# Attention probabilities turned in 32x32 blocks and carried by transfers in place of TensorE transposes

## The chip, the core and the metric

The kernel runs on one core of a Trainium2 chip. A core has TensorE (PE: matmuls, with its weight loads shown as PEld), VectorE (DVE), ScalarE (ACT), GpSimd (POOL), and SyncE (SP), which here only issues transfers (DMA). The engines run side by side, each through its own queue in program order, and meet at semaphores. The metric is the device time of one execution in microseconds (us); lower is better.

## What is computed

One block of a network on 1024 tokens of width 256: half a mixture-of-experts layer, attention, and the second half of the experts. Cut to what matters here:

```python
q = concat([cp @ W_qc, rope(cp @ W_qr)])          # 16 heads, 128 + 64 wide
k = concat([c @ W_kc, rope(x @ W_kr)])
scores = einsum('bhqd,bhkd->bhqk', q, k) / sqrt(192)
scores = where(causal, -inf, scores)
probs = softmax(scores, axis=-1)                  # 1024 x 1024, lower triangle, a head
attn = einsum('bhqk,bhkd->bhqd', probs, v) + io   # io: a small indexed attention
out = attn.transpose(0, 2, 1, 3).reshape(b, s, -1) @ W_o
x = x + 0.5 * ffn(layernorm(x)); x = x + out; x = x + 0.5 * ffn(layernorm(x))
```

All of it is float32. Key and value weights are folded, so that a head has queries and keys of 128 columns and values of 64 columns in the latent space.

## The kernel before

The program has three parts: the first expert layer (to about 100 us), the attention (to about 448 us), and the second expert layer. The attention takes its 16 heads in eight pairs. A pair is 16 units, one for each query tile of 128 rows (`qt`, 0 to 7) and head; a unit covers the `qt + 1` key tiles that the causal mask leaves. The first and the last pair are written out, the six between are a hardware loop. What sets the order is written by hand: each engine has a `body(g)` that goes through the units, and small tables (`LAG`, `PV_AT`, `R_AT`, `Q_NEXT` and others) say at which unit a piece of work stands.

A unit goes through the engines like this. PE makes the scores (L1053 to L1057: three fp32r products of high and low parts from query tile 3 on, plain fp32 products for the first three tiles) into one of two score buffers `S`. DVE adds the causal mask on the diagonal tile (L1434, for `qt` 2 and up; PE adds it by a small product, L1064, for `qt` 0 and 1), and takes the row maximum (L1436). ACT takes the exponential into `probs`, with the row sum (L714). Three units later (`LAG`) PE turns each 128x128 tile of `probs` (L1072) into one of two PSUM buffers `TB`, 72 such transposes a pair; DVE (L1404) and ACT (L587) copy them to `pT0` or `pT1`. From there PE forms probabilities times values (L1090) into the PSUM buffer `C`, query tiles 0 to 3 as one group, 4 to 7 as another; the two heads stand in the two halves of the partitions. DVE takes the reciprocal of the row sums (L1409), POOL widens them (L528), PE turns them (L1080), ACT copies them to `rT`, and DVE multiplies `C` by them into `ctxT` (L1416).

Beside this runs the making of the next pair's queries: five products on PE (L1016 to L1020) into the PSUM buffer `M`, three copies on ACT (L665 to L670), the rotation on POOL (L498 to L501), and the split into high and low parts (ACT L723 and L700, POOL L556 and L536), with the low part of the weights on POOL (L508). In a pair, PE makes two of these at units 0 and 2 for the pair's own second half of the tokens, and two at units 9 and 11 for the next pair's first half. SP issues no transfer in the attention but one at its start and the reload of the expert weights near its end.

After the last pair PE projects the context of each token tile (L1159, 32 records for two of the eight tiles), which DVE adds to `x` (L1466). The second expert layer follows and is not touched.

Of the kernel before, what the change touches and what calls it, by code (L numbers as in the profile page):

```python
# [13 lines left out]
P = 128  # L14
# [40 lines left out]
UNITS = 2 * NT  # L55
LAG = 3


Q_OWN = {0: 0, 2: 1}
Q_NEXT = {9: 0, 11: 1}  # L60
SPLIT_AT = 7
STACK = 72
HI_AT = {4: 0, 6: 1}
LO_AT = {5: 0, 7: 1}
EDGE_AT = UNITS - 2

INDEX_AT = {"selected": 0, "sqkv": 1, "sscores": 2, "smean": 4, "sout": 5, "io": 6, "io_row": 7, "io_all": 8}
VECTOR_DRAINS = (1,)
R_AT = {1: 6, 0: 13}

PV_AT = {1: {4: (0, 1), 6: (2, 3), 8: (4, 5), 10: (6, 7)}, 0: {12: (0, 1), 14: (2, 3)}}
CONTEXT_AT = {1: 11, 0: 0}
# [16 lines left out]
M_ORDER = [("gate", 0, 0), ("gate", 0, 1)] + [("query", h) for h in range(2)]  # L89
C_ORDER = [("bias", 0, i) for i in range(4)] \  # L90
    + [(s,) for s in ("onehot", "rows", "selected", "sqkv", "sscores", "smean", "sout", "io", "io_row", "io_all")]

def tiles_of(v):
    return v // 2 + 1


def chunks_of(v):
    return (tiles_of(v) + GT - 1) // GT


def loop_items():

    items = []
    for u in range(UNITS):
        v = (u - LAG) % UNITS
        items += [(u, "probsT", (v, c), u < LAG) for c in range(chunks_of(v))]
        for group, at in R_AT.items():
            if at == u:
                items.append((u, "sumsT", (group,), group == 1))
    return items  # L110


LOOP_ITEMS = loop_items()
assert len(LOOP_ITEMS) % 2 == 0


def turn_items(g, pair_count=PAIRS):


    first, last = isinstance(g, int) and g == 0, isinstance(g, int) and g == pair_count - 1  # L120
    base = len(T_ORDER)
    before = [len([i for i in range(base) if i % 2 == b]) for b in range(2)]
    missing = [len([1 for n, it in enumerate(LOOP_ITEMS) if it[3] and (base + n) % 2 == b]) for b in range(2)]
    count, out = [0, 0], {u: [] for u in range(UNITS)}
    for n, (u, kind, args, needs_earlier) in enumerate(LOOP_ITEMS):
        if first and needs_earlier:
            continue
        b = (base + n) % 2
        start = before[b] if first else before[b] - missing[b] + g * (len(LOOP_ITEMS) // 2)
        out[u].append((kind, args, b, start + count[b]))  # L130
        count[b] += 1
    return out


def turn_tail():

    last = turn_items(PAIRS - 1)
    seen = [0, 0]
    for items in last.values():
        for _, _, b, prior in items:  # L140
            seen[b] = prior + 1
    order = [("probsT", v, c) for v in range(UNITS - LAG, UNITS) for c in range(chunks_of(v))] \
        + [("sumsT", 1)] + ffn_turns(1, 2)
    out = {}
    for i, key in enumerate(order):
        out[key] = (i % 2, seen[i % 2])
        seen[i % 2] += 1
    return out


def build(nc, a, out):
    ctx = ExitStack()
    with ctx:
# [24 lines left out]
        cosT = sb("cosT", [P, T])[KV:P, :]  # L178
# [41 lines left out]
        probs = sb("probs", [P, 4, T])  # L220

        xn = probs[:, 0:2, :].rearrange("p a (t n) -> p (a t) n", n=D)
        xnT = probs[:, 2:4, :]
# [10 lines left out]
        pT0_base = base()  # L234
        pT0 = sb("pT0", [P, 2, GT, BANK])
        pT1 = sb("pT1", [P, 2, NT, BANK])
# [3 lines left out]
        negmax = sb("negmax", [P, 4])  # L240
# [8 lines left out]
        iorow = sb("iorow", [1, O])  # L249


        early1 = pT1[:, :, :, :].rearrange("p h k n -> p (h k n)")
        wlo = [sb_over(f"wlo{f}", [P, CHUNKS, KD, 2 * O], at) for f, at in enumerate((ctxT_base, pT0_base))]
# [4 lines left out]
        early0 = pT0[:, :, :, :].rearrange("p h k n -> p (h k n)")  # L258
        wqcT = early0[:, 0:4096].rearrange("p (h n) -> p h n", h=NH)
# [28 lines left out]
        S = [ctx.enter_context(nc.psum_tensor(f"S{i}", [P, 2 * BANK], F32)) for i in range(2)]  # L288
        TB = [ctx.enter_context(nc.psum_tensor(f"TB{i}", [P, BANK], F32)) for i in range(2)]
# [28 lines left out]
        rsum_ready, rwide_ready = sem("rsum_ready"), sem("rwide_ready")  # L318
        out_done = sem("out_done")
# [7 lines left out]
        tail = turn_tail()  # L327
# [7 lines left out]
        def t_use(key):  # L335
            if key in tr.at:
                return tr.use(key)
            b, prior = tail[key]
            return TB[b], t_full[b], t_free[b], prior

        def m_use(key):
            if key in mr.at:
                return mr.use(key)
            return M, m_full, m_free, mr.n + (PAIRS - 1) * 4 + 2 + key[2]
# [93 lines left out]
        def _(pool):  # L438
# [92 lines left out]
            for h in range(2):  # L531
                query_rotate(2 + h, h, 0)
# [1025 lines left out]
```

## Time and profile before

| | us |
|---|---|
| median of 3 runs (503.5 to 504.07) | 503.54 |
| the profiled execution | 504.1 |
| its span in the trace | 502.4 |
| PE busy | 483.3 (96%) |
| DVE busy | 338.4 (67%) |
| ACT busy | 252.8 (50%) |
| POOL busy | 213.1 (42%) |

The span is what the trace covers; the 1.7 us around it belong to the execution too. Busy shares are means over parts of very different kind. In the profile the transposes L1072 hold 94.0 us of PE's busy time, and the records of matmuls overlap, so that their mean duration is longer than the step from one to the next. The chain of waits gives the steps.

### The profile page before, as it was taken

What the parts mean: (1) busy time and instruction counts of PE and PEld (TensorE: products, weight loads), DVE (VectorE), ACT (ScalarE), POOL (GpSimd) and SP (SyncE); (2) the same over time, 40 slices, a digit from 0 to 9 for tenths busy, and PEclk for the clock granted to TensorE, in tenths of its full rate; (3) what the DMA queues carried; (4) which work ended last, traced back from release to release, by engine and by line L of the source; (5) the groups of instructions that cost most, each with busy time, mean ns of one, the idle gap of its engine ahead of it and who ended that gap; (6) DMA issues with size and microseconds to landing.
All of it is one profiled execution on the core that took longest, in us unless ns stands there. A gap on an engine that the chain in (4) does not pass through costs nothing.

```text
span 502.4 us, 8039 instructions
## 1 busy us (share of the span) xinstructions
PE 483.3 (96%) x2668; PEld 352.2 (70%) x2668; DVE 338.4 (67%) x770; ACT 252.8 (50%) x535; POOL 213.1 (42%) x183
## 2 busy tenths in 40 slices
PE   7799999998999999999999999999999989999997
PEld 7588884675675675675675675775775668688885
DVE  4999983326876776776776776776776861439886
ACT  4411026555576676666666666666666462403000
POOL 3030053576428538538538538538538117101000
PEclk9899999979999999999999999999999999999999
DMA  8923030000000000000000000000400000000001
GB/s 286 386 74 84 1 106 1 1 0 2 0 1 1 2 0 0 0 0 0 0 0 0 0 0 0 0 0 0 167 1 0 2 1 0 1 0 0 23 21 43
DMA packets 6157, 15.12 MB, mean 30 GB/s; under 512 B 1392, under 2 KB 3960, under 8 KB 5752
## 3 DMA queue, kind: packets, MB, share of 16 engines
q1 hardware_dynamic: 6136, 14.84, 8.3%
q8 instruction: 13, 0.21, 0.2%
q14 instruction: 8, 0.07, 0.0%
HBM read 13.79 MB, written 1.05 MB: 30 GB/s over the span
## 4 chain that ended last, share of the span: by engine, by line
PE 86%; DVE 9%; issue 2%; ACT 2%; DMA 1%; ACTq 0%; DVEq 0%
PE C L1090 14%; PE TB L1072 12%; PE S L810 6%; PE S L812 6%; PE S L811 6%; PE S L1159 6%; PE S L1055 5%; PE S L1054 5%; PE S L1053 5%; PE S L1057 3%; DVE negmax L1436 3%; PE TB L1080 2%; PE S L908 1%; PE S L933 1%; DVE pT L1404 1%
## 5 line engine op out<-in xcount | busy, mean ns | idle before, releaser
L714 ACT ACTIVATE probs<-S,negmax 128x256 f32<-128x256 f32 (+7 forms) x128 | 95.2, 744 | 78.0 <-DVE negmax L1436 77.0
L1404 DVE COPY pT<-TB 128x512 f32<-128x512 f32 (+3 forms) x135 | 79.6, 590 | 51.8 <-PE TB L1072 50.6
L1072 PE MATMUL TB<-ident,probs 128*128 128x128 f32 x576 | 94.0, 279 | 7.5 <-ACT probs L714 4.7
L1436 DVE TENSOR_REDUCE negmax<-S 128x1 f32<-128x256 f32 (+7 forms) x128 | 96.8, 756 | 6.1 <-PE S L1064 2.7
L1072 PEld LDWEIGHTS TB<-ident,probs 128*128 128x128 f32 x576 | 64.5, 140 | 42.9 <-issue 21.3
L1090 PE MATMUL C<-pT,values 128*64 128x512 f32 (+3 forms) x384 | 71.9, 498 | 0.0
L1277 DVE SCALAR_TENSOR_TENSOR x<-S,wts,x 128x256 f32<-128x256 f32 x128 | 61.9, 484 | 8.0 <-PE S L812 4.0
L498 POOL TENSOR_TENSOR turned<-qT,cosT 64x512 f32<-64x512 f32 x32 | 41.0, 1280 | 58.9 <-ACT swapped L670 57.7
L810 PE MATMUL S<-whi,xhi 128*128 128x512 f32 x128 | 51.9, 405 | 0.0
L812 PE MATMUL S<-whi,xlo 128*128 128x512 f32 x128 | 50.8, 397 | 0.0
L811 PE MATMUL S<-wlo,xhi 128*128 128x512 f32 x128 | 50.8, 397 | 0.0
L1053 PE MATMUL S<-k_hi,q_hi 128*128 128x512 f32 (+3 forms) x128 | 50.1, 392 | 0.0
L1434 DVE TENSOR_TENSOR S<-S,causal 128x128 f32<-128x128 f32 x96 | 28.6, 297 | 29.7 <-PE S L1055 26.1
L1090 PEld LDWEIGHTS C<-pT,values 128*64 128x64 f32 x384 | 23.5, 136 | 34.9 <-issue 30.9
L1055 PE MATMUL S<-k_hi,q_lo 128*128 128x512 f32 (+3 forms) x128 | 45.9, 358 | 0.0
L1054 PE MATMUL S<-k_lo,q_hi 128*128 128x512 f32 (+3 forms) x128 | 45.8, 358 | 0.0
L499 POOL TENSOR_TENSOR swapped<-swapped,sinT 64x512 f32<-64x512 f32 x34 | 44.8, 1317 | 0.0
L501 POOL TENSOR_TENSOR qT<-turned,swapped 64x512 f32<-64x512 f32 x32 | 40.8, 1274 | 2.5
L587 ACT COPY pT<-TB 128x128 f32<-128x128 f32 (+3 forms) x57 | 23.1, 406 | 31.8 <-PE TB L1072 31.8
L459 POOL TENSOR_TENSOR xlo<-cpT_room,xhi 128x512 fp32r<-128x512 f32 x8 | 11.3, 1425 | 59.5 <-ACT xhi L603 59.5
L528 POOL TENSOR_TENSOR rwide<-rsum,ones 128x512 f32<-128x512 f32 x16 | 16.7, 1041 | 42.8 <-DVE rsum L1409 41.7
L1057 PE MATMUL S<-keysT,qT 128*128 128x128 f32 (+2 forms) x96 | 29.8, 393 | 0.7 <-DVE ctxT L1345 0.7
(178 smaller groups left out, 792.1 us busy)
## 6 DMA issues: line engine op xcount, KB each, us to landing
wq_room<-in_expert_w SPq DMA_DIRECT2D x8, 512.0 KB, 6.1
pT<-in_W_qc SPq DMA_DIRECT2D x1, 2048.0 KB, 12.3
pT<-in_W_o SPq DMA_DIRECT2D x1, 2048.0 KB, 18.0
x<-in_x SPq DMA_DIRECT2D x4, 256.0 KB, 3.4
wq_room<-in_W_qr SPq DMA_DIRECT2D x1, 1024.0 KB, 5.9
ctxT<-in_W_idx SPq DMA_DIRECT2D x1, 1024.0 KB, 4.9
out<-x SPq DMA_DIRECT2D x3, 256.0 KB, 2.4
pT<-in_W_kc SPq DMA_DIRECT2D x1, 512.0 KB, 13.2
```

The lines of the kernel that those rows point to most:

```text
L714: act.activation(probs[:, u % 4, 0:P * (qt + 1)], S[u % 2][:, 0:P * (qt + 1)], ACT.Exp, bias=negmax[:, u % 4:u % 4 + 1], accum_out=sums[:, ...
L810: pe.matmul(bank, xhi[:, k, cols], whi[:, c, k, :], start=(k == 0), stop=False)
L811: pe.matmul(bank, xhi[:, k, cols], wlo[f][:, c, k, :], start=False, stop=False)
L812: mm = pe.matmul(bank, xlo[:, k, cols], whi[:, c, k, :], start=False, stop=(k == KD - 1))
L1053: pe.matmul(s[:, c:c + n], hi, k_hi[:, c:c + n], start=True, stop=False)
L1054: pe.matmul(s[:, c:c + n], hi, k_lo[:, c:c + n], start=False, stop=False)
L1055: mm = pe.matmul(s[:, c:c + n], lo, k_hi[:, c:c + n], start=False, stop=True)
L1072: mm = pe.transpose(bank[:, k * P:(k + 1) * P], probs[:, v % 4, kt * P:(kt + 1) * P], ident[:, :])
L1090: mm = pe.matmul(C[64 * h:64 * h + 64, q0:BANK], values[:, kt, :], pT[:, h, kt, q0:BANK], start=(kt == 0), stop=(kt == kts - 1))
L1277: ins = dve.scalar_tensor_tensor(out=x[:, t, :], in0=bank[:, e * O:(e + 1) * O], scalar=wts[:, t, 2 * c + e:2 * c + e + 1], in1=x[:, t, :] ...
L1404: dve.tensor_copy(dst, src_of(bank)).then_inc(free, 1)
L1436: dve.tensor_reduce(negmax[:, u % 4:u % 4 + 1], S[u % 2][:, 0:P * (qt + 1)], AX.X, ALU.max, negate=True).then_inc(negmax_ready, 1)
```

## The change

- The probabilities are no longer turned on PE. ACT writes the exponentials into a staging room with each key tile cut into four quarters of 32 keys (`exponential`). DVE turns every 32x32 block where it lies (`turn_blocks`, two units behind). What then lies in the partitions of query quarter b, at the place of key quarter s, has to come to the partitions of key quarter s: SP issues 16 transfers of 32 partitions by 832 elements for each batch (`spread_keys`), into one of two rooms `pT`. PE's product reads the quarters back in order (`weigh`).
- A pair is 12 units: query tiles 0 to 3 with both heads in one unit, then tiles 4, 7, 5, 6 with one head each. The three batches are tiles 0 to 3, tiles 4 and 7, and tiles 5 and 6. All three products of a pair stand in the next pair, at units 1, 4 and 8.
- There are three score buffers `S` in place of two (the third uses the PSUM of `TB`). The mask of tiles 2 and 3 moves from DVE to PE, and tiles 0 to 3 take one maximum for both heads.
- All four query products for the next pair stand at units 3, 5, 7 and 9. The turned sums share the buffer `M` with them, at units 2 and 10. In the order of POOL the weights' low part and the widened sums stand ahead of the split.
- New waits: SP for four turned units and for the product that frees the room; ACT at units 0, 4 and 8 for the landing of the batch from the pair before, whose staging it writes over; PE at each product for the landing.

```diff
-UNITS = 2 * NT
-LAG = 3
-Q_OWN = {0: 0, 2: 1}
-Q_NEXT = {9: 0, 11: 1}
-R_AT = {1: 6, 0: 13}
-PV_AT = {1: {4: (0, 1), 6: (2, 3), 8: (4, 5), 10: (6, 7)}, 0: {12: (0, 1), 14: (2, 3)}}
+GROUPS = ((0, 1, 2, 3), (4, 7), (5, 6))
+TURN_LAG = 2
+OWN_AT = {0: 0, 1: 1}
+NEXT_AT = {3: (0, 0), 5: (1, 0), 7: (0, 1), 9: (1, 1)}
+SUMS_AT = {1: 2, 0: 10}
+VALUES_AT = {1: 0, 4: 1, 8: 2}
...
+            def spread_keys(g, parity, j):
+                src, dst = stage[j], pT[(parity + j) % 2]
+                for b in range(4):
+                    for s in range(4):
+                        sp.dma_start(dst[32 * s:32 * s + 32, b * SLOT:(b + 1) * SLOT],
+                                     src[32 * b:32 * b + 32, s * SLOT:(s + 1) * SLOT]).then_inc(landed[j], 16)
...
+                    sp.wait_ge(staged, UNITS * g + 4 * (j + 1))
+                    if j == 0 and not first:
+                        sp.wait_ge(middle_done, g)
+                    if j == 1:
+                        sp.wait_ge(c_full, cr.n if first else c_group(g - 1, 1) + 1)
+                    if j == 2:
+                        sp.wait_ge(c_full, c_group(g, 0) + 1)
+                    spread_keys(g, parity, j)
...
+            def exponential(u, h):
+                act.activation(slots(stage[j])[:, :, h, at:at + w, :].rearrange("p a k n -> p k a n"),
+                               S[u % 3][:, from_col:from_col + w * P].rearrange("p (k a n) -> p k a n", a=4, n=32), ACT.Exp,
...
+                    if u % 4 == 0 and not first:
+                        act.wait_ge(landed[BATCH[u]], 256 * g)
...
-                    mm = pe.transpose(bank[:, k * P:(k + 1) * P], probs[:, v % 4, kt * P:(kt + 1) * P], ident[:, :])
...
+            def weigh(g, parity, j):
+                pe.wait_ge(landed[j], 256 * (g + 1))
...
+            def turn_blocks(g, u):
+                dve.wait_ge(probs_ready, EXPS * g + exps_until(u))
+                blocks = slots(stage[j])[:, :, heads[0]:heads[-1] + 1, at:at + w, :].rearrange("p a h k n -> p a h (k n)")
+                dve.transpose(out=blocks, in_=blocks).then_inc(staged, 1)
```

PE in the loop, before, from the score unit of query tile 2, head 0 (L1057 128x384) on; L1090 is the product with the values, L1080 the turned sums:

```order
L1057 MATMUL S<-keysT,qT 128x384
L1086 ISA
L1090 MATMUL C<-pT,values 64x512 x4
L1116 REGISTER_ALU
L1072 MATMUL TB<-ident,probs 128x128 x2
L1057 MATMUL S<-keysT,qT 128x384
L1116 REGISTER_ALU
L756 REGISTER_ALU
L1072 MATMUL TB<-ident,probs 128x128 x2
```

PE in the loop, after, from the scores of query tile 1 to the sums (L1049 scores, L1063 mask, L1089 the product, L1071 the turned sums):

```order
L1049 MATMUL S<-keysT,qT 128x256 x2
L1063 MATMUL S<-causal,identb 128x128 x2
L1076 REGISTER_ALU
L1078 ISA
L1089 MATMUL C<-room,values 64x512 x2
L1089 MATMUL C<-room,values 64x384 x2
L1089 MATMUL C<-room,values 64x256 x2
L1089 MATMUL C<-room,values 64x128 x2
L1107 REGISTER_ALU
L1049 MATMUL S<-keysT,qT 128x384 x2
L1063 MATMUL S<-causal,identb 128x128 x2
```

The transposes between the score units are gone; a whole group's product stands behind unit 1, and the sums (L1071) follow these rows.

DVE, after, at the start of a pair in the loop (units 0 and 1, with the turning of the last two units of the pair before, and the reciprocal that POOL waits for):

```order
L1419 TENSOR_REDUCE negmax<-S 128x2
L1400 ISA
L1402 STREAM_TRANSPOSE room<-room 128x4x224
L1409 REGISTER_ALU
L1419 TENSOR_REDUCE negmax<-S 128x2
L1400 REGISTER_ALU
L1402 STREAM_TRANSPOSE room<-room 128x4x224
L1385 REGISTER_ALU
L1386 RECIPROCAL rsum<-sums 128x8
```

Before, the copies L1404 stood in these places, and their source was PE's transposes. Now the source is ACT's exponentials, and the reciprocal of the sums stands behind two of the turnings.

POOL, before and after, at the start of a pair in the loop; before:

```order
L498 TENSOR_TENSOR turned<-qT,cosT 64x512
L499 TENSOR_TENSOR swapped<-swapped,sinT 64x512
L500 ISA
L501 TENSOR_TENSOR qT<-turned,swapped 64x512
L525 REGISTER_ALU
L528 TENSOR_TENSOR rwide<-rsum,ones 128x512
```

and after:

```order
L495 TENSOR_TENSOR ws_lo<-wq_room,ws_hi 128x512
L512 REGISTER_ALU
L515 TENSOR_TENSOR rwide<-rsum,ones 128x512
L540 REGISTER_ALU
L541 TENSOR_TENSOR q_lo<-qT,q_hi 128x512
L540 REGISTER_ALU
L541 TENSOR_TENSOR q_lo<-qT,q_hi 128x512
```

The rotation that stood ahead of the widened sums now ends the pair before, and the weights' low part stands ahead of them.

## Rows read from the trace of the kernel before

**Rows 1.** The page, part 1: busy time of the engines.

```profile
PE 483.3 (96%) x2668; PEld 352.2 (70%) x2668; DVE 338.4 (67%) x770; ACT 252.8 (50%) x535; POOL 213.1 (42%) x183
```

**Rows 2.** Windows of one pair each: busy us by engine, granted clock.

```profile
core 0: us, PE busy (x) PEld busy (x) DVE busy (x) ACT busy (x) POOL busy (x), PEclk, DMA share, GB/s
...
224.20:262.10 37.90, 37.25 (x219) 25.66 (x219) 26.21 (x50) 25.35 (x58) 21.88 (x18) 1.00 0.00 0
...
375.60:411.30 35.70, 33.70 (x200) 22.71 (x201) 25.64 (x49) 21.06 (x50) 12.23 (x10) 1.00 0.00 1
```

**Rows 3.** The chain that ended last, whole span: start, us, what.

```profile
148.46 0.67 PE TB L1072 x4
...
375.55 0.67 PE TB L1072 x4
...
412.37 6.91 PE S L1159 x32
...
427.50 5.74 PE C L1090 x32
```

**Rows 4.** The same chain, one pair (186.3 to 224.3 us).

```profile
188.98 0.44 PE TB L1072 x4
...
190.69 0.43 PE S L1057 x2
...
199.62 0.23 PE S L1053
...
200.32 0.06 PE S L1053
200.38 0.11 PE S L1054
```

**Rows 5.** One pair's groups by shape: count, busy us, mean ns, idle before.

```profile
L1072 PE MATMUL TB<-ident,probs 128*128 128x128 f32 x72 | 11.8, 279 | 0.6 <-ACT probs L714 0.4 <-DVE pT L1404 0.2
...
L1404 DVE COPY pT<-TB 128x512 f32<-128x512 f32 x11 | 7.5, 685 | 3.2 <-PE TB L1072 3.0
...
L1434 DVE TENSOR_TENSOR S<-S,causal 128x128 f32<-128x128 f32 x12 | 3.6, 298 | 3.9 <-PE S L1055 3.4 <-PE S L1057 0.2
...
L1436 DVE TENSOR_REDUCE negmax<-S 128x1 f32<-128x1024 f32 x2 | 2.5, 1225 | 0.1
...
L1404 DVE COPY pT<-TB 128x128 f32<-128x128 f32 x2 | 0.6, 286 | 1.1 <-PE TB L1072 1.1
L1436 DVE TENSOR_REDUCE negmax<-S 128x1 f32<-128x128 f32 x2 | 0.6, 280 | 0.0
```

**Rows 6.** The same groups: POOL's widening, DVE's context product.

```profile
L528 POOL TENSOR_TENSOR rwide<-rsum,ones 128x512 f32<-128x512 f32 x2 | 2.1, 1042 | 2.4 <-DVE rsum L1409 2.2 <-POOL qT L501 0.2
L1416 DVE TENSOR_TENSOR ctxT<-C,rT 128x512 f32 x3 | 2.0, 680 | 0.0
```

**Rows 7.** Timeline of SP, POOL, DVE and PE: start, us, what.

```profile
3.77 1.79 SPq L400 DMA_DIRECT2D wq_room<-in_expert_w  x4
...
98.22 1.29 POOL L499 TENSOR_TENSOR swapped<-swapped,sinT 64x512 f32<-64x512 f32 x1
...
102.17 2.24 POOL L499 TENSOR_TENSOR swapped<-swapped,sinT 64x512 f32<-64x512 f32 x1
...
121.46 1.27 POOL L556 TENSOR_TENSOR q_lo<-qT,q_hi 128x512 fp32r<-128x512 f32 x1 [1.52 <-ACT q_hi L723]
...
101.87 1.42 DVE L1364 TENSOR_TENSOR k_lo<-keysT,k_hi 128x1024 fp32r<-128x1024 f32 x1 [0.88 <-ACT k_hi L695]
...
101.35 0.46 PE L1057 MATMUL S<-keysT,qT 128*128 128x128 f32 x2 [0.69 <-DVE ctxT L1345]
```

**Rows 8.** Transfers: GB/s in 40 slices; issues with KB each and us to landing.

```profile
GB/s 286 386 74 84 1 106 1 1 0 2 0 1 1 2 0 0 0 0 0 0 0 0 0 0 0 0 0 0 167 1 0 2 1 0 1 0 0 23 21 43
...
wq_room<-in_W_qr SPq DMA_DIRECT2D x1, 1024.0 KB, 5.9
...
out<-x SPq DMA_DIRECT2D x2, 128.0 KB, 1.7
```

More of the change, by code:

```diff
@@ L89, with m_count @@
 M_ORDER = [("gate", 0, 0), ("gate", 0, 1)] + [("query", h) for h in range(2)]
+M_OWN = 2
+M_TURN = [("sums", 1)] + [("query", h, half) for half in range(2) for h in range(2)] + [("sums", 0)]
+def m_count(g, key):
+    first = len(M_ORDER) + M_OWN
+    if isinstance(g, int) and g == 0:
+        return first + M_TURN[1:].index(key)
+    start = first + len(M_TURN) - 1 + (g - 1) * len(M_TURN)
+    if isinstance(g, int) and g == PAIRS - 1:
+        return start + [("sums", 1), ("sums", 0), ("last", 1)].index(key)
+    return start + M_TURN.index(key)
@@ L113 @@
[L113 to L132, printed above, removed]
@@ L135, in turn_tail @@
[L135 to L148, printed above, removed]
+T_TAIL = ffn_turns(1, 2)
 def build(nc, a, out):
@@ L1096, in _ @@
             for i in range(4):
                 pe.wait_ge(y_free[i], y_base)
-            pe.wait_ge(tr.use(("values",))[2], tr.use(("values",))[3] + 1)
+            for key in T_ORDER[-2:]:
+                pe.wait_ge(tr.use(key)[2], tr.use(key)[3] + 1)
             use = cr.use(("rows",))
@@ L1132, in body @@
-                    for kt in PV_AT[0].get(u, ()):
-                        pv(0, kt, c_group(g, 0))
-                    for item in probs_items[1:]:
-                        turn(g, *item)
-                    if queries_at(u, g):
-                        i, h, half = queries_at(u, g)
-                        if i == 2:
+                    if u in (MERGED, MERGED + 1):
+                        pe.wait_ge(qlo_ready, 2 * g + u - MERGED + 1)
+                    scores(u)
+                    if u in VALUES_AT and not first:
+                        weigh(g - 1, 1 - parity, VALUES_AT[u])
@@ L1139, in body @@
+                    if first and u in OWN_AT:
+                        query(OWN_AT[u], 1, len(M_ORDER) + OWN_AT[u])
+                    if u in NEXT_AT and not last:
+                        h, half = NEXT_AT[u]
+                        if (h, half) == (0, 0):
                             pe.wait_ge(wslo_ready, g + 2)
-                        query(rotation(g, i), h, half)
+                        query(h, half, m_count(g, ("query", h, half)))
                     if first:
@@ L1144, in body @@
                                 index_steps[name]()
[L1145 to L1152 removed]
+                    if u == SUMS_AT[1] and not first:
+                        sums_turn(2 * g - 1, m_count(g, ("sums", 1)))
+                    if u == SUMS_AT[0]:
+                        sums_turn(2 * g, m_count(g, ("sums", 0)))
+            body(0, 0)
+            with pe.Fori(1, PAIRS - 1, 2) as g:
+                body(g, 1)
+                body(g + 1, 0)
+            body(PAIRS - 1, 1)
             def project(t):
```

427 lines of the change are left out of this document (197 added, 230 removed).

## The prediction

> **What bounds the kernel now.** I read the busy shares first: PE is busy 96% of the span, DVE 67% [rows 1]. Then the windows of single pairs, since the change lives in the attention: in a pair of 37.9 us PE is busy 37.25, DVE 26.2, ACT 25.35 and POOL 21.9, at full clock [rows 2]. So PE is the bound there, and DVE is next with 11 us to spare. Then the chain of waits over one pair, which gives the steps from one instruction to the next. The length of a pair is (375.55 - 148.46) / 6 = 37.85 us [rows 3], and six pairs run like that. The first pair begins with its scores at 101.35 us [rows 7] and lasts to 148.5; the last one holds 33.7 us of PE work [rows 2].
>
> **The change on PE.** The steps are these [rows 4]: a 512-column fp32r product 0.23, one of 128 columns 0.06 to 0.11, an fp32 product of 256 columns 0.43 (so 0.22 and 0.65 for 128 and 384), a mask product (128 columns of bf16) I put at the same 0.06, a transpose 0.11 (four in 0.44; 0.17 each at a pair's start [rows 3]). Products with values: 26 key-query tiles for both heads in 5.74 [rows 3], 0.22 a tile.
> - Removed: 72 transposes. They hold 11.8 us of busy time [rows 5], but at 0.11 and a little over a step they are 8 to 9 us of path a pair. The stalls of the pair boundary, where PE waited for ACT and DVE, go with them.
> - Kept, for one pair after the change: scores of tiles 3 to 7 for both heads 2 x (5 x 0.70 + 0.28 + 0.35 + 0.53 + 0.69) = 10.7; tiles 0 to 2, 2 x (0.22 + 0.43 + 0.65) = 2.6; eight mask products 0.5 (four more than before); four query products of five steps 4.6; turned sums 1.2; products with values 36 x 0.22 + 3 x 0.15 = 8.4. The columns of the last are the same as before; that they are cut shorter and read in runs of 32 I take to cost nothing; the other end is that each of the 38 pays one smallest step more, 0.06, 2.3 us a pair. Sum 28.0, say 28.1.
>
> **On DVE.** A maximum over n elements costs 0.145 + 1.055 n/1000 us by its ends, 0.280 at 128 and 1.225 at 1024 [rows 5]. The elements stay 9216 a pair, in 12 instructions for 16: 11.5 us. Masks 8 for 12 at 0.298: 2.4. No row shows the 32x32 turning. The nearest is the copy it replaces, 0.286 at 128 and 0.685 at 512 elements [rows 5], so 0.15 + 1.04 n/1000. All 9216 elements in 12 instructions: 11.4 us, in place of 10 us of copies (the elements that ACT copied come to DVE). From below, two elements at a time would give 6.6; from above, two passes over each element 21. I take 11.4, because every float32 row here goes at one element a cycle. The Trainium skill agrees on this point ("Vector Engine (DVE) Microarchitecture Reference", § 3.8: the array is pipelined to sustain one element per cycle per lane); no run here shows it yet. Context 2 x 0.68 [rows 6] and reciprocals 0.4 end the list: 27 us of records. The next one starts about 0.08 before the last record ends, so 25 to 27 us: close under PE's 28.1.
>
> **On ACT and POOL.** ACT loses its share of copies, 25.35 to 22.5; its strided output I take as free. POOL keeps its 22 us plus short pauses, 24. Neither is the bound by its sum.
>
> **Transfers.** A batch is 128 partitions x 3328 elements, 1.70 MB, in 16 transfers of 106 KB. SP needs 1.79 / 4 = 0.45 us for each [rows 7], 7.2 us a batch, 21.6 a pair. The last one lands some 2 to 3 us later (128 KB: 1.7 us [rows 8]). The bytes alone take 4.4 us at the best slice's 386 GB/s and 9.6 us at the 1,024 KB in 5.9 us [rows 8]. I take 10 us from the last turned unit to landing. The first batch is ready near 18 us of a pair and wanted at 32; the second at 28 and wanted at 42.5; the third, after the first product, at 6 and wanted at 22. So L = 10 is covered by slack of 3.5 us or more each, and three batches fill 22 to 29 us of a 30 us pair. The cover is thin: from about 13 us a batch it is gone. The Trainium skill has a rule that speaks against this change ("SBUF — State Buffer", § Door 1: The DMA port swizzle): partitions 0..31 reach 8 of 16 ports, 189 GB/s at 1 MiB. By that a batch would be an estimated 9.0 us and three 27, which still fits.
>
> **A new wait.** At unit 2 PE turns the sums of the pair before. They need DVE's reciprocal, which stands behind all of units 10, 11, 0 and most of 1, then POOL's widening. By the costs above the scores of unit 10 end 1.85 us before the boundary; from there DVE needs 2.8 (mask, maximum, a turning, context), 2.2, 1.35 and 1.7 us: 6.2 after the boundary. POOL adds 1.04 [rows 6] and two hops: 7.5. PE would be at its sums after 0.65 + 1.0 + 2.3 (product of batch 0) + 1.4 = 5.4. It waits about 2.2 us. Behind that wait stand the scores of unit 3, for which DVE has its backlog done by then. Before, the same sums stood at unit 6 and never waited. POOL's own queue gives nearly the same point: the last rotation ends 3.8 after the boundary, the weights' low part at 6.5, the widening at 7.6. So a pair takes 28.1 + 2.3 = 30.4 us.
>
> **The sum**, against the profiled execution's 504.1 (the median is 0.6 below it):
> - six pairs: 6 x (37.85 - 30.4) = 44.7.
> - the last pair: no query products, 23.5 on PE, DVE the bound with 26.5 against some 33 to the last scores: 6.2.
> - the first pair: its own second-half queries are now needed at unit 4 and no longer at unit 8. PE waits for POOL's two rotations and splits to about the same moment as before, when the second split began at 121.46 us [rows 7], with less done. After that 18.5 us of PE work, 21 of DVE's: some 4 us gained, 0 to 8 as bounds.
> - the tail: 23 us of products and projections (6.91 twice, 5.74) [rows 3] stay on PE; the last batch lands about 15 us behind the last scores, under the projections. 0.4 us.
> - expert layers: 0.
>
> Together 55: 504.1 - 55.1 = 449.
>
> **Rivals.**
> - *No wait at the sums.* If DVE runs ahead (its overlaps are larger than I count) a pair is 28.5 us: 11 us less, 438. For it: DVE's records overlap by 0.1 in places. Against it: two queues arrive at the same point. 9%.
> - *More hops and small waits* (three PSUM buffers, strided operands at a cost): 31.5 to 34 us a pair, 456 to 472. 14%.
> - *The turning is two cycles an element.* DVE at 35 to 36 us a pair becomes the bound: 504 - 6 x 2.3 - 3 = 487, or 480 if it overlaps. For it: an in-place turning is no copy. 8%.
> - *The turning keeps POOL off the memory.* One two-input DVE instruction stretches a POOL one from 1.29 to 2.24 [rows 7]. If DVE's 11 us did it in full, POOL had 24 + 11 = 35 us a pair: 484. Against it: the turning reads one tensor. The other DVE rows of the loop read PSUM, so the trace cannot tell. 6%.
> - *Transfers bind, still faster.* At 11.5 us each for three batches, one after another, a pair is 34.5: 504 - 20 - 6 = 475. 8%.
> - *Transfers bind, slower than before.* From 12.6 us a batch (0.79 us for each 106 KB transfer, 135 GB/s) three of them exceed 37.85. At 13.5 us: seven boundaries x 2.7 us more and no gain in the first pair: about 520. In its favour: nothing in the trace moves SBUF to SBUF, and each transfer touches only 32 partitions on either side. Against it: the best slice carries 386 GB/s. 5%.
>
> **How the numbers follow.** The walked case, 440 to 456, has 50%; I name its middle, 449. For 8 in 10 I take in the case without the wait, the small waits, the bound by transfers at 475 and the slow turning or POOL up to 485: 437 to 485. Left out are a slower kernel and the far ends. A measurement of this kernel can tell 0.2% (1 us) from no change. Faster by more: 0.93; within: 0.01; slower: 0.06.
>
> **What would show each step.** Pairs of 30 to 31 us in the windows, with PE at 27 to 29 busy. The turning of 1024 elements at 1.2 us; 2.3 would be the slow one. At the start of each pair PE idle some 2 us, released by POOL's widened sums. SP's issues at 0.45 us and landings within 10 us of the fourth turning; if PE's wait at a product ends on a transfer, the transfers bind. POOL's rotation at 1.28 us as before; if it reads 2, memory is shared. The prediction is wrong if the pair is over 34 us, and first of all by a batch's time.

## The result

The changed kernel takes 481.94 us (median of 4 runs, 479.2 to 483.51) against 503.57 for the kernel before. The ratio is 0.9563, with a 95% interval of 0.9518 to 0.9607. It is 21.6 us faster. The forecast was 449, a gain of 54.6: the sign was right and the time lies in the range, but less than half of the gain came. The profiled execution took 479.2 us, 24.9 less than the 504.1 of before, and the accounts below use that pair.

From the page of the kernel after: part 1, against [rows 1], the granted clock in 40 slices, and the transfers between the rooms (count, KB each, us from issue to landing):

```profile
PE 425.5 (89%) x2348; PEld 322.2 (67%) x2348; DVE 335.7 (70%) x667; ACT 228.3 (48%) x478; POOL 213.2 (45%) x183
...
PEclk9799999987689899999999999999999989999999
...
room<-room SPq DMA_DIRECT2D x384, 104.0 KB, 2.2
```

PE lost 58 us of records, but its share fell from 96% to 89%: it now waits. In the attention the clock falls in slices 9 to 12 and in 14, which is the first pair and the start of the second, and again in slice 33, behind the wait of the last pair.

One steady pair in the windows (busy us by engine, granted clock, share and rate of the transfers), against [rows 2]:

```profile
220.20:252.10 31.90, 28.84 (x180) 21.17 (x179) 25.35 (x37) 22.34 (x51) 21.95 (x19) 1.00 0.70 165
```

All idle times of PE in that pair, and the largest at both ends of the attention (timeline; in brackets the idle time ahead and what ended it):

```profile
106.25 1.19 PE L1049 MATMUL S<-keysT,qT 128*128 128x128 f32 x4 [5.21 <-POOL qT L488]
128.07 0.79 PE L1016 MATMUL M<-cp_hi,ws_hi 128*128 128x512 f32 x1 [6.29 <-POOL ws_lo L495]
153.78 0.66 PE L1071 MATMUL M<-ident,rwide 128*128 128x128 f32 x4 [4.36 <-ACT swapped L662]
...
156.31 1.05 PE L1049 MATMUL S<-keysT,qT 128*128 128x128 f32 x4
...
219.10 0.66 PE L1071 MATMUL M<-ident,rwide 128*128 128x128 f32 x4 [1.72 <-ACT swapped L662]
227.80 0.66 PE L1071 MATMUL M<-ident,rwide 128*128 128x128 f32 x4 [1.34 <-POOL rwide L515]
250.97 0.66 PE L1071 MATMUL M<-ident,rwide 128*128 128x128 f32 x4 [1.72 <-ACT swapped L662]
...
348.28 0.61 PE L1049 MATMUL S<-keysT,qT 128*128 128x128 f32 x4
...
367.67 3.03 PE L1089 MATMUL C<-room,values 128*64 128x256 f32 x28 [1.47 <-DMA room<-room]
381.83 4.54 PE L1089 MATMUL C<-room,values 128*64 128x512 f32 x16 [7.01 <-DMA room<-room]
```

A steady pair is 250.97 - 219.10 = 31.87 us, 1.5 over the forecast. It holds two waits at turned sums: one at unit 10 (1.72), which the forecast did not have, and one at unit 2 (1.34), which it had at 2.3. The four-record score rows at 156.31 and 348.28 are unit 0 of the second and of the last pair. The last row is the product of the last pair's first batch.

The account of the 24.9 us needs PE's last 64 projection records in both kernels (chain; after, then before), and unit 0 of the second pair before (timeline):

```profile
409.36 13.81 PE S L1148 x64
```

```profile
434.26 13.85 PE S L1159 x64
```

```profile
146.10 0.39 PE L1057 MATMUL S<-keysT,qT 128*128 128x128 f32 x2
```

| stretch | before | after | gained | forecast |
|---|---|---|---|---|
| start to unit 0 of the second pair | 146.10 | 156.31 | -10.2 | +4 |
| six pairs | 6 x 37.85 = 227.1 | 348.28 - 156.31 = 192.0 | 35.1 | 44.7 |
| last pair to the end of the projections | 448.1 - 373.2 = 74.9 | 423.2 - 348.3 = 74.9 | 0 | 6.6 |

The last pair before begins at 146.10 + 227.1 = 373.2. So 14.2 us are missing in the first pair, 9.6 in the loop and 6.6 at the end.

What went as forecast: the turnings on DVE and the maxima (groups by shape, one pair):

```profile
L1402 DVE STREAM_TRANSPOSE room<-room 128x1024 f32<-128x1024 f32 x3 | 3.7, 1234 | 0.0
...
L1415 DVE TENSOR_REDUCE negmax<-S 128x1 f32<-128x1024 f32 x2 | 2.5, 1226 | 0.1
...
L486 POOL TENSOR_TENSOR swapped<-swapped,sinT 64x512 f32<-64x512 f32 x4 | 5.1, 1284 | 0.0
```

1024 elements are turned in 1.234 us, for 1.2 in the forecast; the trace thus bears out § 3.8 of the Trainium skill's "Vector Engine (DVE) Microarchitecture Reference". POOL's rotations stay at 1.28 us, so the turning does not stretch them.

SP's queue in two pairs (timeline), and at the last pair's start:

```profile
218.81 64.21 SPq L391 DMA_DIRECT2D room<-room  x98
...
366.04 2.02 SPq L410 DMA_DIRECT2D wq_room<-in_expert_w  x4
368.15 32.20 SPq L391 DMA_DIRECT2D room<-room  x48
```

Its waits in the same stretch of some 64 us:

```profile
SPq L391 <- DVE room L1402: 1.8, 3, 0.7
```

98 issues took 64.21 - 1.8 = 62.4 us, 0.64 us each, not 0.45 (the expectations below say 0.646, from a shorter stretch). A pair's 48 need about 31 us of its 31.87. Each transfer lands 2.2 us after its issue began (the page's row above), so the bytes do not pile up behind the issues. SP is almost a second bound.

### The profile page after: what moved, and what is told of

Its sections match the earlier page's. It is cut to its first block, busy times and chain, and to the rows that moved or that the text cites. A ratio compares the mean times of both kernels' runs of the same rounds, so it can differ in the third digit from the quotient of the medians.

```text
span 477.5 us, 7447 instructions
## 1 busy us (share of the span) xinstructions
PE 425.5 (89%) x2348; PEld 322.2 (67%) x2348; DVE 335.7 (70%) x667; ACT 228.3 (48%) x478; POOL 213.2 (45%) x183
## 3 DMA queue, kind: packets, MB, share of 16 engines
HBM read 13.79 MB, written 1.05 MB: 31 GB/s over the span
## 4 chain that ended last, share of the span: by engine, by line
PE 64%; DVE 13%; ACT 6%; POOL 5%; SPq 5%; issue 4%; DMA 1%; DVEq 0%; ACTq 0%; POOLq 0%
PE C L1089 9%; PE S L1148 6%; PE S L1056 5%; PE S L810 5%; PE S L812 5%; PE S L811 5%; PE S L1058 5%; PE S L1057 5%; SPq L391 4%; DVE x L1259 3%; PE S L1049 2%; PE M L1016 2%; ACT room L700 2%; PE M L1071 2%; DVE negmax L1415 2%
## 5 line engine op out<-in xcount | busy, mean ns | idle before, releaser
L700 ACT ACTIVATE room<-S,negmax 128x256 f32<-128x256 f32 (+7 forms) x128 | 94.3, 739 | 90.3 <-DVE negmax L1415 64.6
L1402 DVE STREAM_TRANSPOSE room<-room 128x768 f32<-128x768 f32 (+4 forms) x96 | 92.5, 965 | 0.0
L1089 PE MATMUL C<-room,values 128*64 128x256 f32 (+3 forms) x608 | 69.4, 380 | 8.5 <-DMA room<-room 8.5
L485 POOL TENSOR_TENSOR turned<-qT,cos_room 64x512 f32<-64x512 f32 x32 | 41.1, 1283 | 65.8 <-ACT swapped L662 65.7
L1415 DVE TENSOR_REDUCE negmax<-S 128x1 f32<-128x640 f32 (+3 forms) x64 | 65.6, 1025 | 2.2
L1089 PEld LDWEIGHTS C<-room,values 128*64 128x64 f32 x608 | 41.1, 139 | 34.0 <-issue 9.3
L1057 PE MATMUL S<-k_lo,q_hi 128*128 128x512 f32 (+3 forms) x128 | 46.7, 365 | 0.0
L1413 DVE TENSOR_TENSOR S<-S,causal 128x128 f32<-128x128 f32 x64 | 18.5, 290 | 39.0 <-PE S L1058 38.9
L1419 DVE TENSOR_REDUCE negmax<-S 128x2 f32<-128x256 f32 (+3 forms) x32 | 25.8, 807 | 19.7 <-PE S L1063 19.7
L1049 PE MATMUL S<-keysT,qT 128*128 128x128 f32 (+2 forms) x96 | 27.8, 420 | 5.2 <-POOL qT L488 5.2
L1071 PE MATMUL M<-ident,rwide 128*128 128x128 f32 x64 | 10.3, 284 | 23.1 <-ACT swapped L662 14.7
L1056 PEld LDWEIGHTS S<-k_hi,q_hi 128*128 128x128 f32 x128 | 24.7, 193 | 7.8 <-issue 3.0
```

Of the source, the lines that this page charges most:

```text
L700: act.activation(slots(stage[j])[:, :, h, at:at + w, :].rearrange("p a k n -> p k a n"), S[u % 3][:, from_col:from_col + w * P].rearrange( ...
L1056: pe.matmul(s[:, c:c + n], hi, k_hi[:, c:c + n], start=True, stop=False)
L1057: pe.matmul(s[:, c:c + n], hi, k_lo[:, c:c + n], start=False, stop=False)
L1089: mm = pe.matmul(cols[64 * h:64 * h + 64, t0:t0 + (count - 1) * out_step + 1:out_step, :], values[:, kt, :], blocks.rearrange("p a t n -> ...
L1402: dve.transpose(out=blocks, in_=blocks).then_inc(staged, 1)
L1415: dve.tensor_reduce(negmax[:, u % 3, h:h + 1], S[u % 3][:, 0:w], AX.X, ALU.max, negate=True).then_inc(negmax_ready, 1)
```

## The experiments

Theories: (A) the sums' wait for buffer `M` at unit 10; (B) the chain of reciprocal and widening to the sums at unit 2; (C) SP's time for an issue, or (D) the bytes behind it; (E, F) POOL's order in the first pair; (G, H) what is left when these are mended together; (I, J) the clock in the first pair; (K, L) the reload in SP's queue; (M) the issues never bind. Results first (ratio to the kernel before, 95% interval):

| run | us, median | ratio | steady pair |
|---|---|---|---|
| changed kernel | 481.94 | 0.9563 [0.9518, 0.9607] | 31.87 |
| sums at 11 | 477.14 | 0.9488 [0.9428, 0.9547] | 31.2 |
| sums at 4 and 11 | 475.69 | 0.9447 [0.9412, 0.9482] | 31.2 (30.0 to 33.5) |
| wide | 473.79 | 0.9390 [0.9368, 0.9411] | 31.87 |
| wide, sums at 4 and 11 | 461.14 | 0.9160 [0.9118, 0.9202] | 29.99 |
| no sums | 475.91 | 0.9442 [0.9424, 0.9460] | 30.8 (29.3 to 32.8) |
| no sums, wide | 456.90 | 0.9057 [0.9021, 0.9093] | 28.8 |
| half the bytes | 481.02 | 0.9535 [0.9463, 0.9607] | 31.87 |
| POOL's order | 474.80 | 0.9444 [0.9399, 0.9489] | 31.87 |
| idle products | 476.27 | 0.9453 [0.9429, 0.9477] | 31.87 |
| reload later | 477.81 | 0.9498 [0.9463, 0.9534] | 31.87 |
| all together | 453.74 | 0.8989 [0.8976, 0.9002] | 29.95 |
| all, no idle products | 459.52 | 0.9098 [0.9073, 0.9122] | 29.96 |

The runs of one kernel lie up to 6 us apart here, those of the kernel before within 2.2. The steady pair is 31.86 or 31.87 us in the traces of all six kernels that leave the loop's order alone. Their first pairs differ: unit 0 of the second pair stands at 156.3 in the changed kernel, at 159.5 with wide transfers and at 160.8 with half the bytes, with more of the stretch at the lower clock. So pair lengths and waits decide, more than medians.

**1. The sums one unit later.**

```diff
-SUMS_AT = {1: 2, 0: 10}
+SUMS_AT = {1: 2, 0: 11}
```

> One number moved: the turning of the first group's sums from unit 10 to unit 11 of the pair, in PE's and ScalarE's order. Base: the changed kernel, 481.9 us by the median, 479.2 in its profiled execution, steady pair 31.87 us with PE waits of 1.72 us at unit 10's sums (on ScalarE's swapped copies of query (1,1)) and 1.34 at unit 2's. Theory A, the buffer M alone: the 1.72 us go and nothing takes their place, pair 30.15, 6 x 1.72 = 10.3 us less, 471.5. Theory B, the chain to unit 2's sums (my forecast had it at 2.2 to 2.3): PE is earlier, the chain is not, the wait there grows to 2.3, pair 31.1, 4.6 us less, 477. Theory C, SyncE's issues: 48 a pair at 0.646 us are 31.0 us, so a pair can't fall under 31.0, 5 us less at most, 477 to 480, with SyncE waiting 0 and PE waiting for landed batches. B and C are told apart by what ends PE's waits.

PE's idle times in a pair:

```profile
217.29 0.66 PE L1071 MATMUL M<-ident,rwide 128*128 128x128 f32 x4 [0.52 <-ACT swapped L662]
225.38 0.66 PE L1071 MATMUL M<-ident,rwide 128*128 128x128 f32 x4 [1.71 <-POOL rwide L515]
248.51 0.66 PE L1071 MATMUL M<-ident,rwide 128*128 128x128 f32 x4 [0.48 <-ACT swapped L662]
```

The wait for `M` fell from 1.72 to 0.5, the one at unit 2 grew from 1.34 to 1.7 and 1.8, and the pair is 31.2. Neither A alone (30.15) nor exactly B (a wait of 2.3) came. B's mechanism holds: PE waits for the widened sums, and in no pair of the loop for a batch. C's floor of 31.0 is just below, so this run can't exclude it.

**2. Wide transfers.** One transfer takes all four slots of 32 source partitions.

```diff
-                    for s in range(4):
-                        sp.dma_start(dst[32 * s:32 * s + 32, b * SLOT:(b + 1) * SLOT],
-                                     src[32 * b:32 * b + 32, s * SLOT:(s + 1) * SLOT]).then_inc(landed[j], 16)
+                    sp.dma_start(dst[:, b * SLOT:(b + 1) * SLOT],
+                                 src[32 * b:32 * b + 32, :].rearrange("p (s n) -> p s n", s=4)).then_inc(landed[j], 16)
...
-                               S[u % 3][:, from_col:from_col + w * P].rearrange("p (k a n) -> p k a n", a=4, n=32), ACT.Exp,
+                               S[u % 3][:, from_col:from_col + w * P].rearrange("p (k n a) -> p k a n", a=4, n=32), ACT.Exp,
```

> The same bytes in the same 128 descriptors' worth of rows, but 4 transfers a batch for 16: one transfer takes 32 partitions x 4 slots (13.3 KB a partition) and lands on all 128 partitions, key 4n + a of a tile in place of key 32a + n, for which the exponentials read PSUM in steps of four elements. 12 issues a pair for 48. Theory C, SyncE's issue time (0.646 us each whatever it carries): SyncE's time falls from 31.0 to about 8 us a pair; the 7.0 us wait of PE in the last pair falls to 0 to 1.5; steady pairs keep PE's two waits (1.72 and 1.34) and stay at 31.5 to 31.9; 473 to 476 us. Theory D, the 0.646 is the queue pushing back because the bytes move slowly (5.1 MB a pair at some 165 GB/s): the four issues take 2.6 us each, the wait stays at 7 and the time at 482.

SP's queue in two pairs, and its waits there:

```profile
221.23 59.25 SPq L390 DMA_DIRECT2D room<-room  x24
```

```profile
SPq L390 <- DVE room L1401: 17.0, 6, 3.7
SPq L398 <- PE C L1088: 4.7, 2, 2.6
SPq L402 <- PE C L1088: 2.4, 2, 1.2
SPq L400 <- PE C L1088: 1.5, 2, 0.8
```

24 issues in 59.25 - 25.6 = 33.7 us: 1.4 us each for four times the bytes. SP now waits almost half its time. As C said, the steady pair does not move while PE's own waits stand. But C's "0.646 us each whatever it carries" missed: SP's time fell to 17 us a pair, not to 8, so a wide issue does cost more. The last pair's wait fell only to 5.6 us, not to 0 to 1.5; run 10 shows why. In the profiled executions all that this run gains lies behind unit 0 of the last pair: 124.6 us to the end for 129.2.

**3. No turned sums.** Their reciprocals, widening, turning and copies are left out; the factors are ones.

> Leaves out the turned sums altogether: no reciprocals, no widening on POOL, no turning on PE, no copies of them on ScalarE; the factors are ones. PE's work falls from 28.84 to 27.6 us a pair, and both waits of the steady pair (1.72 and 1.34) have nothing left to wait for. Theories A and B (these two waits are all that PE loses): pair 27.6 to 28.2, 6 x 3.9 = 23 us less, about 458. Theory C (SyncE's 48 issues x 0.646): pair 31.0, PE waits some 3 us a pair for landed batches, 5 us less, about 477, and the last pair's wait is 7 us or longer.

PE's idle times from one pair to the next:

```profile
217.27 1.13 PE L1040 MATMUL S<-keysT,qT 128*128 128x256 f32 x4 [1.05 <-ACT room L696]
228.43 4.71 PE L1080 MATMUL C<-room,values 128*64 128x256 f32 x32 [2.26 <-DMA room<-room]
250.08 1.13 PE L1040 MATMUL S<-keysT,qT 128*128 128x256 f32 x4 [1.05 <-ACT room L696]
```

All that PE had waited for is gone, 1.2 us of work too, and the pair is still 30.8 on average: PE waits for landed batches, with SP waiting 0.2 us in two pairs. In the longest pair, 32.8, the clock was also at its lower level for some 3 us behind such a wait. C holds, and the time came out as C had it (475.9).

**4. POOL's order in the first pair.** The low part of the next weights ahead of the low parts of the queries, and ScalarE's rounding of them one unit earlier.

```diff
-WEIGHTS_AT = {0: 2, 1: 0}
+WEIGHTS_AT = {0: 1, 1: 0}
...
                         query_rotate(rotation(0, h, 1), h, 1, len(M_ORDER) + h)
+                    low_query_weights(1)
```

> First pair only: ScalarE rounds the next pair's query weights after unit 1 in place of unit 2, and POOL makes their low part right behind the first pair's own two rotations, ahead of the low parts of its second-half queries. Theory E: the 6.29 us for which PE stands idle at 128.1 us (released by POOL's low part of the weights) shrink to some 3, with half as much work at the lower clock behind it: 3 to 5 us less, 477 to 479. Theory F: the low parts of the queries, which PE wants at units 4 and 5, come 1.3 us later and PE waits there instead: within 1 us of 481.9. Steady pairs are the same in both.

```profile
124.23 0.50 PE L1015 MATMUL M<-cp_hi,ws_hi 128*128 128x512 f32 x1 [2.93 <-POOL ws_lo L495]
```

6.29 became 2.93, as E said, and no wait took its place. The gain was 7.1 us by the medians and 4.6 in the profiled executions, more than the 3.4 of the wait: the clock in 125:160 rose from 0.82 to 0.95.

**5. Wide, and both sums moved** (the second group's to unit 4, behind the first query product).

```diff
-SUMS_AT = {1: 2, 0: 10}
+SUMS_AT = {1: 4, 0: 11}
-M_TURN = [("sums", 1)] + [("query", h, half) for half in range(2) for h in range(2)] + [("sums", 0)]
+M_TURN = [("query", 0, 0), ("sums", 1), ("query", 1, 0), ("query", 0, 1), ("query", 1, 1), ("sums", 0)]
```

> The wide transfers (12 issues a pair) together with both turnings of sums moved: the second group's from unit 2 to unit 4 of the next pair, behind the first query product, the first group's from unit 10 to 11. So neither of PE's two steady waits (1.72 and 1.34 us) has its cause, and SyncE has slack (it waited 16 of 35 us in the wide run). Theory G, these three are all that kept a pair at 31.9 us: pair 28.8 to 29.3 us (PE's own 28.84), 6 x 2.8 = 17 us less than the wide run's 473.8, about 457. Theory H, the transfers or VectorE's chain bind underneath: pair 30 to 31.5, 463 to 470, with PE's waits at landed batches (transfers) or at the next scores (VectorE).

The window of one pair, then PE's idle times, the last of them in the last pair:

```profile
218.90:248.90 30.00, 29.07 (x179) 21.15 (x180) 25.11 (x37) 22.35 (x52) 21.94 (x18) 1.00 0.78 170
```

```profile
244.12 0.66 PE L1070 MATMUL M<-ident,rwide 128*128 128x128 f32 x4 [0.53 <-ACT swapped L661]
253.66 0.50 PE L1055 MATMUL S<-k_hi,q_hi 128*128 128x512 f32 x1 [0.49 <-POOL q_lo L540]
...
365.78 4.02 PE L1088 MATMUL C<-room,values 128*64 128x512 f32 x16 [5.93 <-DMA room<-room]
```

29.99 us a pair, 97% of it PE. The causes that G named are right, but two small waits of 0.5 each stood behind them, and the time (461.1) and the pair lie between G's figures and H's. Neither wait is for a batch or for scores, as H had it. At the end, the chain shows the landing of the last pair's first batch:

```profile
355.15 10.59 DMA room<-room
365.78 1.12 PE C L1088
```

SP began its last issue at 355.15; it landed 10.6 us later. The 2 MB of the reload had been issued just ahead of it. The chain alone does not show how much of the 10.6 is theirs; run 10 puts it at 1.4 us.

**6. No sums, wide.** The computation left out is that of run 3.

> No turned sums, and the wide transfers: against the run without sums and with 16 transfers a batch, only the number of issues changes (12 for 48 a pair, same bytes). That run had pairs of 30.8 us on average, SyncE without a wait, PE waiting for landed batches 8 times (19.5 us). Theory C, 48 issues x 0.646 us set those 30.8: now 27.6 to 28.2 us a pair, waits for landed batches only in the last pair. Theory D, the bytes take that long: 30.8 again.

28.8 us a pair, no steady wait for a landed batch. PE's one wait per pair is 1.05 us at unit 1, for the exponentials that free the score buffer. Against run 3 the bytes are the same; the number of issues differs, and with it how many partitions one transfer reaches (128 for 32). Run 7 tells the two apart as far as bytes go. So 2.0 us a pair are C's. The forecast of 27.6 to 28.2 had left out the 1.05.

**7. Half the bytes.** The second head's half of each transfer is left out. (POOL also clears one small piece of the room at the start; that line is not shown.)

```diff
-                        sp.dma_start(dst[32 * s:32 * s + 32, b * SLOT:(b + 1) * SLOT],
-                                     src[32 * b:32 * b + 32, s * SLOT:(s + 1) * SLOT]).then_inc(landed[j], 16)
+                        sp.dma_start(dst[32 * s:32 * s + 32, b * SLOT:b * SLOT + SLOT // 2],
+                                     src[32 * b:32 * b + 32, s * SLOT:s * SLOT + SLOT // 2]).then_inc(landed[j], 16)
```

> Leaves out the second head's half of every transfer: 48 issues a pair as in the changed kernel, 32 rows each, but 1664 bytes a row for 3328. What is not moved is stale. Theory C, an issue costs what it costs: 0.64 us each again, pair 31.8, the last pair's wait 6 to 7 us. Theory D, the queue pushes back on bytes: 0.45 us each, as for the loads at the start, SyncE waiting 9 us a pair and the last pair's wait near 0.

```profile
218.77 64.46 SPq L391 DMA_DIRECT2D room<-room  x99
```

```profile
SPq L391 <- DVE room L1403: 1.7, 3, 0.7
```

62.8 us for 99 issues: 0.63 us each with half the bytes, against 0.64. D falls for these transfers. The last pair's longest wait is 5.2, between C's 6 to 7 and D's 0.

**8. Idle products in the first pair.** The identity times itself, 22 ahead of unit 0 and 26 ahead of the next pair's first query.

```diff
+                    if first and u == 0:
+                        fill(S[1], FILL[0])
...
+                            if first:
+                                pe.wait_ge(m_free, m_count(g, ("query", h, half)))
+                                fill(M, FILL[1])
                             pe.wait_ge(wslo_ready, g + 2)
```

> The changed kernel with products of the identity with itself, written where the next product overwrites them: 22 (4.8 us) where PE stood idle 5.2 us before the first pair's unit 0, and 26 (5.7 us) where it stood idle 6.3 us at 128 us. They do no useful work. Theory I, the idle times themselves lowered the clock (0.77 and 0.82 of full in 100:125 and 125:160), and the work behind them ran at half: the granted clock there goes to 0.95 or more, 4 to 8 us less than 481.9, and the runs lie closer together than their 479 to 484. Theory J, the clock is lowered for another reason, or PE was not the bound there (POOL's rotations were): within 1.5 us of 481.9.

The first pair in windows (the granted clock is the first number behind POOL's), the kernel before, the changed kernel, then this one:

```profile
100.00:125.00 25.00, 22.58 (x117) 15.96 (x117) 11.32 (x31) 13.85 (x32) 17.69 (x14) 0.86 0.00 1
125.00:160.00 35.00, 33.22 (x192) 23.05 (x191) 25.45 (x45) 22.83 (x53) 18.00 (x15) 1.00 0.00 1
```

```profile
100.00:125.00 25.00, 16.57 (x86) 13.36 (x85) 7.88 (x15) 13.39 (x32) 15.47 (x12) 0.77 0.00 0
125.00:160.00 35.00, 27.57 (x115) 19.74 (x117) 22.33 (x33) 16.89 (x36) 19.51 (x16) 0.82 0.35 82
```

```profile
100.00:125.00 25.00, 24.42 (x174) 21.82 (x174) 7.88 (x15) 13.57 (x32) 16.68 (x13) 0.93 0.00 1
125.00:160.00 35.00, 29.47 (x145) 20.67 (x145) 25.03 (x38) 19.11 (x41) 21.29 (x19) 0.95 0.43 101
```

The granted clock rose to 0.93 and 0.95 and 5.7 us went (4.6 in the profiled executions), by work of no use: theory I, though 0.93 is short of its 0.95, and the runs lie 3.5 us apart, hardly closer than before. Idle time is not the whole cause: in the kernel before, PE stood idle for only 0.69 us ahead of its first scores, and the clock of 100:125 was 0.86 all the same.

**9. The reload later.** SP's four loads of expert weights stand behind the last pair's first batch.

```diff
                     spread_keys(g, parity, j)
+                    if isinstance(g, int) and g == PAIRS - 1 and j == 0:
+                        sp.wait_ge(wslo_ready, PAIRS)
+                        for c in range(CHUNKS):
+                            sp.dma_start(wraw[:, c, :, :], a["expert_w"][:, c, :, :]).then_inc(wexp_again[c], 16)
```

> The changed kernel with one block moved in SyncE's queue: the four reloads of the expert weights (2.02 us of issues) go from ahead of the last pair's transfers to behind its first batch. Theory K, the last pair's 7.0 us wait is that of a queue that runs late: the first batch is issued 2.0 us earlier, the wait is 5.0 us, 2 us less, 480. Theory L, the batch is late because it is turned late: the wait stays at 7.0 and the time at 482. Rival: the reloads are wanted sooner than they then come, and the wait turns up ahead of the second expert layer.

```profile
377.96 2.37 PE L1090 MATMUL C<-room,values 128*64 128x512 f32 x16 [3.03 <-DMA room<-room]
```

7.0 became 3.0, more than the 2.0 of K. The trace has the rest: the 16 issues took 10.1 us for 10.6, and the last landed 1.6 us behind them for 3.0, now that the reload's bytes are not ahead. But these two waits at products still sum to 6.6 us, the other of 3.6 being at the last batch, which now has the reload ahead of it. So the end is only partly mended: from unit 0 of the last pair to the end it takes 127.9 us for 129.2. The 4.1 us by the medians are more than this change can be given.

**10. All together**, with 22 and 12 idle products.

> All that helped, together: wide transfers, the sums at units 4 and 11, POOL's and ScalarE's order of the first pair, the reload behind the last pair's first batch, and the idle products (22 ahead of unit 0, 12 ahead of the first query of the next pair). Sum of the parts as measured, from 461.1 us (wide with sums moved): the clock of the first pair 5.6, its shorter wait 3 (6.3 to 2.9), the last pair's wait 5.9 to 0 to 1: 446 to 448. If the parts overlap (the shorter wait and the filled one are the same us): 450.

453.74 us: 28.2 less than the changed kernel, 50.4 less than the kernel before (504.16 beside it), and some 6 above the sum of the parts. PE still waits at the last pair's first batch. Its fourth turning (timeline), two steps of the chain, and PE (timeline):

```profile
344.81 1.23 DVE L1411 STREAM_TRANSPOSE room<-room 128x1024 f32<-128x1024 f32 x1
...
346.66 2.97 SPq L391
...
350.32 8.87 DMA room<-room
...
359.24 4.54 PE L1089 MATMUL C<-room,values 128*64 128x512 f32 x16 [4.51 <-DMA room<-room]
```

The batch is turned by 346.04 and SP begins at once, with nothing of the reload ahead, and it lands at 359.19: 13.1 us for 1.70 MB. SP's four issues took from 0.54 to 3.25 us, the long ones behind others of the same size. In run 5 it took 14.6 us. PE wants the batch 8.7 us after the turning in both runs. So of run 5's wait of 5.9 us the reload made 1.4; the other 4.5 are the time of a wide batch itself. Wide transfers mend SP's share of the loop, not the time to the landing of one batch.

**11. The same without idle products.**

> The same without the idle products. If the clock answers to PE standing idle: granted clock in 100:125 at 0.77 to 0.80 again and 3 to 5 us more than the run with them, 450 to 452. If the shorter wait at 128 us already does it: the same time within 1 us.

5.8 us more, for 3 to 5 expected, and the clock in 100:125 is lower than the 0.77 to 0.80 expected. The shorter wait alone does not keep the clock:

```profile
100.00:125.00 25.00, 19.80 (x84) 16.90 (x84) 4.58 (x9) 10.18 (x22) 12.49 (x11) 0.66 0.00 0
125.00:160.00 35.00, 29.34 (x133) 20.37 (x132) 27.18 (x42) 22.58 (x52) 24.57 (x21) 0.90 0.43 90
```

**12. Narrow transfers, both sums moved.**

> The turned sums at units 4 and 11 with the 16 narrow transfers a batch: the fourth corner of a square whose others are the changed kernel (pair 31.87 us), wide alone (31.87) and wide with the sums moved (29.98). Theory C, SyncE's 48 issues at 0.646 us: 31.0 us a pair, SyncE without a wait, PE waiting for landed batches; 6 x 0.9 = 5 us less than 481.9, about 477. Theory M, the issues never bind and the sums' waits were all: 29.98 a pair, 470.

SP's queue over four pairs, and its waits there:

```profile
189.87 125.67 SPq L391 DMA_DIRECT2D room<-room  x194
```

```profile
SPq L391 <- DVE room L1402: 0.5, 1, 0.5
```

194 issues almost without a gap, 0.645 us each. PE waits 13.4 us in all for landed batches, 3.8 of it in the six pairs and 9.5 in the last one. As in run 3, the longest pair (33.5) also has some 3 us at the lower clock. The square is complete: wide alone gains nothing in the steady pair, the sums alone 0.7 us, both 1.9. Each limit covered the other.

## Why the prediction missed

- **What bounds the kernel, the removed transposes.** Right. PE is the bound, with 28.84 us a pair for a forecast of 28.1. In the timeline of that pair the queries take 0.3 us more than forecast, the scores some 0.9 more and the turned sums 0.4 less. Seven fp32r products that begin a new group step 0.29 to 0.34 us, where the forecast priced all at 0.23.
- **DVE, ACT, POOL.** Right: 25.35, 22.34 and 21.95 us for 25 to 27, 22.5 and 22 (24 with pauses). Neither slow turning nor POOL's contention showed.
- **A new wait at unit 2.** The mechanism was right: 1.34 us for 2.3, and 1.7 to 1.8 once PE is not held earlier.
- **Failed, a wait missed in the loop.** "So a pair takes 28.1 + 2.3 = 30.4 us" walked PE, DVE and POOL, but not the single buffer `M`: at unit 10 ACT still had the query of unit 9 in it. That cost 1.72 us a pair; run 1 took 1.2 of it away and won 0.6, since the other wait grew. The pair of 31.87 is outside the walked 30 to 31 and falls in the rival "more hops and small waits" (31.5 to 34), which had 14%.
- **Mis-sized: SP's issues.** "SP needs 1.79 / 4 = 0.45 us for each" came from loads from memory. These 32-partition transfers take 0.64, 31 us a pair for 21.6, with all of their bytes or with half (run 7). That is the rival "transfers bind" in another form: SP, not bytes. (The rival's own sum is off: 504 - 20 - 6 is 478, not 475.) On the Trainium skill's figure, an estimated 27 us for three batches ("SBUF — State Buffer", § Door 1): run 6 moved the same bytes in pairs of 28.8 us without a steady wait for them, in transfers that leave 32 partitions and reach all 128, which agrees with it but does not test it closer. A single batch took longer than the 9.0 us estimated from that figure: 13.1 us in run 10.
- **Failed: the first pair.** "some 4 us gained, 0 to 8 as bounds" was -10.2. It rested on POOL's rotations ending as before. What it left out: unit 0 now needs both heads rotated (5.21 us idle, and 4.9 of the 10.2 are lost by the first scores, at 106.25 for 101.35); the next pair's query stands at unit 3, and its weights stood last in POOL's queue (6.29); and the clock, 0.77 and 0.82 where the kernel before had 0.86 and 1.00. Runs 4, 8 and 11 show the second and the third; no run removed the cause of the first. The 4.36 at 153.78 is the wait for `M` again: it is 3.1 in runs 1, 5 and 12, which move that turning by a unit, and what is left was not tried.
- **Failed: the last pair and the tail.** "6.2" and "0.4" were 0. The forecast said "the last batch lands about 15 us behind the last scores, under the projections". It looked at the last batch; the first one is wanted before the projections, and came 7.0 us late. The term that failed is "I take 10 us from the last turned unit to landing". The fourth turning of that batch (timeline of DVE):

```profile
363.49 1.24 DVE L1402 STREAM_TRANSPOSE room<-room 128x1024 f32<-128x1024 f32 x1
```

It ends at 364.73, PE wants the batch 10.1 us later, at 374.82, and it lands 17.1 us later: SP comes to it 3.4 us late (1.3 for the batch before, 2.1 for the reload, which stands in the same queue), needs 10.6 us for 16 issues in place of 7.2, and the last lands 3.0 behind them. Behind the wait the product itself took 4.54 us at a granted clock of 0.50; in run 9, behind a shorter wait, 2.37. Run 9 took the reload away and left 3.0 us of wait; with wide transfers 4.5 remain (run 10).

Of the missing 30 us, 14 lie in the first pair, 10 in the loop, 7 at the end: the edges of the pipeline cost more than the steady state, and the forecast spent its care on the latter. The prediction's own sign of being wrong, a pair over 34 us, did not appear, as it looked at the loop alone. That 481.9 lies inside 437 to 485 is in part luck: the upper end was there for a slow turning or a slowed POOL, and neither came.

## What to carry to other kernels

Price an issue from a transfer of the same kind, and multiply by the count before looking at bytes; merging four transfers to one cut SP's share from 31 to 17 us a pair here, but a batch still took 13 us to land. When work moves to an idle queue, read what already stands in that queue at both ends of the loop, and walk every single-buffered tile, not only the engines. Of two limits that cover each other, removing one shows little or nothing: try both edits apart and together.

## What the runs showed of the hardware

- An issue of 32 rows between places in SBUF held SP 0.64 us with 104 KB and 0.63 with 52 KB, and landed 2.2 us after it began. One of 128 rows with 416 KB held it 1.4 us in the mean of the loop of run 2, and 0.54 to 3.25 in one batch of run 10. A load of 512 KB from memory took 0.45 to 0.5, and 1.05 where it stood behind wide transfers (4.21 us for four in run 2).
- PE idle for 5.2 us was followed by a granted clock of 0.67 in 107:117 in the changed kernel and of 0.50 in run 11, with 0.83 where idle products filled the gap (run 8). 0.50 is the 1.2 GHz level. The kernel before had 0.72 in 107:117 without such a gap, so the gap is one cause and not the only one. The mean clock differs between runs of the same kernel, and the times with it: the changed kernel's four have 0.961 (479.2 and 481.5 us), 0.953 (482.4) and 0.950 (483.5).
- ScalarE read PSUM in steps of four elements at the same cost: 1.117 us for 1024 elements (run 2), 1.116 without steps.
- DVE's turning of 32x32 blocks of float32 cost 0.435 us at 256 elements, 0.968 at 768 and 1.234 at 1024, which is 1.04 us per 1000 elements and 0.17 on top.
